# Four single context transfers, x turned ahead of the last value tile, and queries evicted ahead of a DMA issue, in a four-stage cross-attention kernel

## The diff under test

Three parts. The context comes in four transfers, one per slice, each with a semaphore of its own, and TensorE does 3, 2 and 1 identity products (`busy`) before it waits for slice 1, 2 and 3, where it did 2 before slice 1 alone. In the list, N(0) stands ahead of V(0, 2) where it stood behind it. ScalarE evicts the high part of a query before it issues the transfer of query n + 3, where it issued it first. The amount of work is the same, but for four identity products.

```diff
--- before.py
+++ after.py
@@ -78,7 +78,7 @@
 
 
 def _work():
-    o = [("K", 0), ("K", 1), ("LN", 0)] + [("V", 0, t) for t in range(KT)] + [("N", 0), ("Q", 0), ("Q", 1)]
+    o = [("K", 0), ("K", 1), ("LN", 0), ("V", 0, 0), ("V", 0, 1), ("N", 0), ("V", 0, 2), ("Q", 0), ("Q", 1)]
     for n in range(NHEAD):
         quad, j = divmod(n, QH)
         h = n % H0
@@ -323,7 +323,7 @@
 
         raw_loaded = [sem(f"raw_loaded{i}") for i in range(RAW)]
         part_loaded = {(i, j): sem(f"part_loaded{i}_{j}") for i, load in enumerate(LOADS) for j in range(len(load) - 1)}
-        ctx_loaded = sem("ctx_loaded")
+        ctx_loaded = [sem(f"ctx_loaded{k}") for k in range(C - 1)]
         q_loaded = [sem(f"q_loaded{i}") for i in range(QRING)]
         vrow_loaded = sem("vrow_loaded")
         row_loaded = [sem(f"row_loaded{i}") for i in range(ROWSLOTS)]
@@ -377,8 +377,8 @@
                 eng.wait_ge(raw_loaded[i % RAW], 16 * (i // RAW + 1))
 
         def context_loaded(eng, k):
-            if k == 0:
-                eng.wait_ge(ctx_loaded, 16)
+            if k < C - 1:
+                eng.wait_ge(ctx_loaded[k], 16)
             else:
                 loaded(eng, "ctxT")
         plain = lambda name, k, lo, n: slot(name)[:, k * D + lo:k * D + lo + n]
@@ -466,11 +466,11 @@
                     sp.dma_start(rowbuf[i % ROWSLOTS][:, :], d["rows"][i:i + 1, :].broadcast_to((SQ, D))
                                  ).then_inc(row_loaded[i % ROWSLOTS], 16)
 
-                def load_context(k, n):
-
-                    part = slice(k * SKP, (k + n) * SKP)
+                def load_context(k):
+
+                    part = slice(k * SKP, (k + 1) * SKP)
                     sp.dma_start(slot("ctxT")[:, part], d["ctxT"][:, part]).then_inc(
-                        raw_loaded[0] if k + n == C else ctx_loaded, 16)
+                        ctx_loaded[k] if k < C - 1 else raw_loaded[0], 16)
 
                 def load_piece(n):
 
@@ -482,15 +482,16 @@
                     sp.dma_start(qraw[:, n, :], d["qw"][n]).then_inc(q_loaded[n], 16)
 
 
-                load_context(0, 1)
+                load_context(0)
                 load_piece(0)
-                load_context(1, C - 1)
-                sp.wait_ge(ctx_loaded, 16)
+                for k in range(1, C):
+                    load_context(k)
+                context_loaded(sp, 0)
                 load_piece(1)
                 loaded(sp, ORDER[0][1:])
                 load_piece(2)
                 sp.dma_start(cols[:, :], d["cols"]).then_inc(cols_loaded, 16)
-                context_loaded(sp, 1)
+                context_loaded(sp, C - 1)
                 load_piece(3)
                 loaded(sp, ORDER[1][1:])
                 load_piece(4)
@@ -578,8 +579,8 @@
                     bank_turn(pe, ("K", n))
                     for k in range(C):
                         if n == 0:
-                            if k == 1:
-                                busy(2, xbank)
+                            if k:
+                                busy(4 - k, xbank)
                             pe.wait_ge(ctx_split, k + 1)
                         mm = products(pe, unit_bank(("K", n))[:, 0:SKB], part(f"K{quad}", j, k * P, P),
                                       c.at(slice(None), k, slice(0, SKB)), k == 0, k == C - 1)
@@ -956,13 +957,12 @@
 
                 def Q(n):
                     unit_done(act, ("Q", n))
-                    if n + QRING < NHEAD:
-
-                        act.dma_start(qraw[:, n % QRING, :], d["qw"][n + QRING]).then_inc(q_loaded[n % QRING], 16)
                     if n >= 2:
                         act.wait_ge(s_done, n - 1)
                     nc.scalar.activation(q.high[:, n % 2, :], unit_bank(("Q", n))[:, 0:SQ], ACT.Identity,
                                          bias=qcols[:, n:n + 1]).then_inc(proj_high, 1)
+                    if n + QRING < NHEAD:
+                        act.dma_start(qraw[:, n % QRING, :], d["qw"][n + QRING]).then_inc(q_loaded[n % QRING], 16)
                     if n == 1:
                         act.wait_ge(brow_done, C + 1)
                         nc.scalar.copy(brow[:, 0:D], xbank[0:KW, :]).then_inc(brow_out, 1)
```

## What the kernel has to compute

```python
def _cross_attention(q_in, kv_in, wq, bq, wk, bk, wv, bv, wo, bo, bias_k, bias_v):
    qh = (q_in @ wq + bq).reshape(b, q_len, H, K)
    kh = (kv_in @ wk + bk).reshape(b, t, H, K)
    vh = (kv_in @ wv + bv).reshape(b, t, H, K)
    kh = jnp.concatenate([kh, jnp.broadcast_to(bias_k, (b, 1, H, K))], axis=1)
    vh = jnp.concatenate([vh, jnp.broadcast_to(bias_v, (b, 1, H, K))], axis=1)
    logits = jnp.einsum('bqhk,bthk->bhqt', qh, kh) / scale
    weights = jax.nn.softmax(logits, axis=-1)
    ctx = jnp.einsum('bhqt,bthk->bqhk', weights, vh).reshape(b, q_len, H * K)
    return ctx @ wo + bo

def _forward(x, xf_1, xf_2, ...):                 # L0; xf_1 and xf_2 are both the context
    x = x + _cross_attention(_layer_norm(x, ln1_scale, ln1_offset), xf_1, ...)
    x = x + _cross_attention(_layer_norm(x, ln2_scale, ln2_offset), xf_2, ...)
    h = _layer_norm(x, ln_mlp_scale, ln_mlp_offset)
    return x + jax.nn.gelu(h @ w_fc1 + b_fc1, approximate=False) @ w_fc2 + b_fc2

x = _L0_xattn_ref(x, ctx_2048, ctx_2048, ...)
x = _L1_xattn_ref(ctx_2048, x, mask, ...)         # 16 heads of 32 over context and x, MLP
x = _L2_xattn_ref(x, ctx_2048, mask, ...)         # 32 heads of 16, 8 key heads, layer norm
x = _L3_xattn_ref(x, ctx_2048, ...)               # one head of 512
```

## Baseline

| what | value |
|---|---|
| time, median of 3 runs (lowest, highest) | 437.25 us (436.63, 437.39) |
| profiled execution, its own time | 437.5 us |
| its span, slowest core (all cores) | 435.7 us (431.9 to 435.7) |
| TensorE products busy, whole span | 412.8 us, 95% |
| VectorE, ScalarE, GpSimd busy | 255.6 us 59%, 228.3 us 52%, 82.9 us 19% |
| products of K(0), k = 1 start | 9.63 us |
| first piece of K(1): low part, start and length | 10.42 us, 0.69 us |
| last product of V(0, 2) starts | 24.09 us |
| Q(0) and Q(1) on TensorE, start | 27.12 us |
| S(0), T(0) on TensorE, start | 29.55 us, 37.41 us |
| DMA share of the 16 engines, 16 to 24 us and 44 to 60 us | 1.02, 0.51 |

### Its profile

How to read it: one execution, slowest core, us unless ns; L and a number is a source line. 1 busy time by engine, 2 the same in 40 slices (tenths; PEclk the granted TensorE clock), 3 DMA queues, 4 the chain that set the end, 5 groups by cost and what they waited for, 6 DMA issues and landing times.

```text
span 435.7 us, 8089 instructions; the slowest of 8 cores (431.9 to 435.7 us)
## 1 busy us (share of the span) xinstructions
PE 412.8 (95%) x2933; PEld 360.4 (83%) x2933; DVE 255.6 (59%) x561; ACT 228.3 (52%) x560; POOL 82.9 (19%) x142
## 2 busy tenths in 40 slices
PE   5989999999998999999999999999889999898896
PEld 5868999999987889999989989988558987666884
DVE  2557676565678466656657646555774454885321
ACT  4545474455567454644556546645674363995210
POOL 1602242231433023312314220001003001000000
PEclk8799999999999999999999999999999999999999
DMA  6999653464345253534442251887502599400200
GB/s 185 272 317 335 206 158 121 138 216 137 139 147 177 65 145 122 156 129 153 145 145 98 98 193 51 272 287 242 191 2 96 134 332 286 160 2 10 90 2 21
DMA packets 15127, 67.26 MB, mean 154 GB/s; under 512 B 1704, under 2 KB 2184, under 8 KB 8816
## 3 DMA queue, kind: packets, MB, share of 16 engines
q1 hardware_dynamic: 10642, 58.77, 42.0%
q10 hardware_dynamic: 4446, 7.97, 6.3%
HBM read 66.50 MB, written 0.23 MB: 153 GB/s over the span
## 4 chain that ended last, share of the span: by engine, by line
PE 79%; ACT 8%; DVE 5%; DMA 4%; issue 2%; POOL 1%; ACTq 0%; SPq 0%; DVEq 0%
PE bank_proj L250 11%; PE bank_proj L252 11%; PE bank_proj L251 11%; PE bank_proj L606 6%; PE bank_o L638 5%; ACT ps L1067 3%; PE bank_x L250 3%; PE bank_x L252 3%; PE bank_x L251 3%; PE bank_proj L539 3%; PE bank_o L668 3%; PE bank_s L668 2%; PE bank_t L623 2%; DMA raw<-in_block 2%; PE bank_o L779 2%
## 5 line engine op out<-in xcount | busy, mean ns | idle before, releaser
L1161 DVE TENSOR_TENSOR piece_low<-raw,piece_high 128x512 fp32r<-128x512 f32 x100 | 71.6, 737 | 16.5 <-ACT piece_high L905 16.5
L1544 POOL TENSOR_SCALAR p<-p,rinv 112x376 f32<-112x376 f32 x32 | 39.2, 1226 | 166.5 <-DVE rinv L1261 166.5
L905 ACT CAST piece_high<-raw 128x512 fp32r<-128x512 f32 x100 | 59.2, 616 | 10.6 <-DMA raw<-in_block 10.5
L250 PE MATMUL bank_proj<-ctxT_high,piece_high 128*128 128x376 f32 (+1 forms) x144 | 49.7, 345 | 2.9 <-DVE ctxT_low L1267 2.0
L252 PE MATMUL bank_proj<-ctxT_high,piece_low 128*128 128x376 f32 (+1 forms) x144 | 49.4, 343 | 0.0
L251 PE MATMUL bank_proj<-ctxT_low,piece_high 128*128 128x376 f32 (+1 forms) x144 | 49.3, 342 | 0.0
L250 PE MATMUL bank_proj<-vblock_high,ctxT_high 128*126 128x512 f32 (+1 forms) x120 | 46.2, 385 | 0.4 <-DVE vblock_low L1161 0.4
L252 PE MATMUL bank_proj<-vblock_high,ctxT_low 128*126 128x512 f32 (+1 forms) x120 | 45.8, 382 | 0.0
L251 PE MATMUL bank_proj<-vblock_low,ctxT_high 128*126 128x512 f32 (+1 forms) x120 | 45.8, 382 | 0.0
L943 ACT ACTIVATE kT_high<-bank_proj,cols 128x375 fp32r<-128x375 f32 x32 | 18.3, 572 | 40.4 <-PE bank_proj L252 40.4
L1161 DVE TENSOR_TENSOR vblock_low<-raw,vblock_high 128x512 fp32r<-128x512 f32 x38 | 31.3, 831 | 11.1 <-ACT vblock_high L905 11.1
(11 more groups left out here) (214 smaller groups left out, 864.1 us busy)
## 6 DMA issues: line engine op xcount, KB each, us to landing
raw<-in_block SPq DMA_DIRECT2D x32, 1024.0 KB, 6.7
qraw<-in_qw ACTq DMA_DIRECT2D x29, 256.0 KB, 4.0
raw<-in_m0up SPq DMA_DIRECT2D x4, 1024.0 KB, 5.9
raw<-in_m1up SPq DMA_DIRECT2D x4, 1024.0 KB, 10.6
raw<-in_block SPq DMA_DIRECT2D x8, 256.0 KB, 4.5
row<-in_rows SPq DMA_DIRECT2D x8, 224.0 KB, 11.1
raw<-in_l1q SPq DMA_DIRECT2D x1, 1024.0 KB, 7.2
raw<-in_l1kl SPq DMA_DIRECT2D x1, 1024.0 KB, 9.3
```

Source lines behind the costliest of these rows:

```text
L250: pe.matmul(out, sh, mh, start=first, stop=False)
L905: nc.scalar.copy(split_piece(u)[0], raw_piece(u)).then_inc(w_high, 1)
L1161: nc.vector.tensor_tensor(low, raw_piece(u), high, ALU.subtract).then_inc(w_split, 1)
L1544: nc.gpsimd.tensor_scalar(p[:, n % 2, 0:SKB], p[:, n % 2, 0:SKB], rinv[:, n % 2:n % 2 + 1], None, ALU.mult).then_inc(p_normed, 1)
```

## Forecast, written ahead of the run

TensorE, busy 95% of the span, was taken to bound the kernel. Context 0.6, turn 1.2 and eviction 0.4 us summed to 2.2 us, so 435.0 us, range 432.4 to 436.8.

## On the chip

The edit cost 0.7% of the run time.

The change made the kernel slower: 440.64 us against 437.32 us in the same series, and a ratio of 1.007 (95% interval 1.0048 to 1.0092), about 3.1 us. These two medians are of all runs; every other time and ratio in this document leaves out the runs in which a die of the chip was disturbed, and then the changed kernel took 439.4 to 441.4 us (median 439.9 of five) and the kernel before 436.6 to 437.4 us (median 437.1 of four). The profiled execution took 439.38 us, the lowest of them, with a span of 437.6 us on its slowest core, core 4; the cores lie between 432.3 and 437.6 us.

What follows compares the result with a forecast made beforehand.

Steps and rivals of the forecast that it cites:

- A gain made in the first 40 us carries to the end.: Whole kernel: TensorE, busy 95% of the span, hardly waits from about 44 us, so earlier gains last; no size.
- Freed from featT (the turned x), VectorE still reaches the first maximum earlier.: Before S0: VectorE gains despite copying the value tile and splitting two pieces first; part of the turn's net 1.2 us.
- The context's slices in transfers of their own: Kernel start: single slices let early products run while slice 3 is under way; half of six counted, about 0.6 us.
- some core would keep the low clock: 10 to 16 us: smaller gaps may spare up to 2.4 us, but some of eight cores probably stays low; none counted.
- Turning x ahead of the last value tile: Before the first query: the value tile behind the turn covers the 1.2 us wait for featT; net 1.2 us.
- The query's eviction ahead of a DMA issue: Q0 to S0 and layer two's start: the 0.40 us issue leaves the way; about 0.4 us.
- The sum, 2.2 us: Whole kernel: context 0.6, turn 1.2 and eviction 0.4 us together, giving 435.0 us.
- The strongest way to the other side: Slices and value pieces: slice 3 about 1 us later, another core at low clock, no earlier pieces; 438.3 us; slower 0.07.

## Looking back

### Why the prediction was wrong

The forecast was 435.0 us, faster by 2.2 us. The kernel became slower by about 3.1 us (ratio 1.007, 1.0048 to 1.0092). Against the kernel before as it ran in two later series (medians 438.0 and 438.2 us), the changed kernel's median of 439.9 us is 1.7 to 1.9 us more.

**The main cause.** The changed kernel reaches its first softmax earlier than a 1 MB block of weights lands. ScalarE and VectorE work through fixed lists, and in these the casts and subtractions of three pieces of that block stand ahead of the first maximum and exponential. None of those pieces is needed before the work on the third head. On the slowest core ScalarE waits 4.04 us for the block, which lands at 32.63 us, and TensorE waits 4.5 us before it turns the first probabilities. That alone only takes the lead back: the first turn of probabilities starts at 36.6 us in the mean of the cores, where it was 36.2. (Turn of probabilities means the transposition that follows each softmax.) The loss comes behind it: six of eight cores then run at a lower granted clock (0.61 to 0.79 from 36 to 44 us, of the levels 1.2 and 2.4 GHz), and from the first turn to the first values' products they need 7.3 to 8.4 us instead of 5.7. Two runs show the cause directly. With the same transfers, but those casts moved behind the third query, the kernel took 434.7 us, ratio 0.9924 (0.9904 to 0.9945). There the block landed no earlier than in the changed kernel (31.7 us in the mean, against 31.1), and the first turn of probabilities still came at 32.9 us. With the casts left in place and 0.67 MB of bias rows issued behind the block, it took 435.15 us, ratio 0.9928 (0.9901 to 0.9954); the block then landed at 27.6 us. In the kernel before, moving the same casts brought the first turn of probabilities only 1.1 us forward, where in the changed kernel it brought 3.7.

**Step by step.**

- "A gain made in the first 40 us carries to the end." This is the step that failed. It holds behind 44 us: from the first values' products to the end the kernels before and after and all six variants took 391.4 to 392.2 us in the mean. It does not hold inside the 40 us. There the DMA engines were full in the kernel before (share 0.94 to 1.02 from 10 to 44 us), and the block was issued at 17.0 to 17.1 us in the mean before and after the change: an earlier TensorE does not make it land earlier. With the lists as they are, the block sets when the first softmax can start. With x turned behind the last value tile again, the first query product came 1.1 us later and the first turn of probabilities at the same time (36.59 and 36.58 us).
- "Freed from featT (the turned x), VectorE still reaches the first maximum earlier." Wrong, and for the same reason. The forecast took VectorE's list as work that is ready. Three subtractions in it, 0.6 us each, were work that waits for the block: the maximum starts at 33.7 us in the mean of the cores, where it was 33.4.
- The context's slices in transfers of their own, 0.6 us and perhaps the clock: right as a wait removed, but too small, since the clock was counted at nothing. With x turned behind the tile again, so that this part alone acted ahead of it, the first query product came at 24.55 us in the mean where the kernel before had 25.72, 1.2 us earlier. TensorE's wait of 2.0 us for the second slice fell to 0.2 us, and with four transfers and the added identity products no core was at the low clock from 6 to 16 us, where five had been (0.66 to 0.83). With the context back in two transfers four cores were low again. I had held that some core would keep the low clock. One did lose it later, at 16 to 20 us (0.57), behind 1.9 us of waits for value pieces; it came to the block late, waited 0.5 us and ended among the fastest (433.1 us).
- Turning x ahead of the last value tile, 1.2 us: right as a wait removed, 1.1 us at the first query product. The query's eviction ahead of a DMA issue, 0.4 us: not confirmed, and not run alone. The wait before the first scores was 0.5 us after 0.4, since the low part of the query now stands behind a copy and two subtractions on VectorE. Even with the casts out of the way in both kernels, first query product to first turn of probabilities took 9.6 us without the change and 9.7 with it. And where layer two starts, nothing of it shows beyond the 0.2 us by which the two kernels differ in the mean from the first values' products to the end (391.9 and 391.7 us).
- The sum, 2.2 us: where the block is out of the way the three parts give as much, but in part by luck, as the context gave more than its term and the eviction nothing that shows. With the casts behind the third query in both kernels, the mean span was 432.9 us without the change and 430.7 with it. That is one execution of each, and the two times, 437.96 and 434.7 us, differ by more.
- The strongest way to the other side named full DMA queues and the low clock, at 438.3 us. It looked at the wrong pieces, the value pieces, and at the wrong mechanism, slices that land late. The last slice landed at 8.0 us in the mean of the cores, earlier than the three together before (8.5). And the block landed at 31.1 us with the context in four transfers and at 31.0 with two.

**How the loss divides.** In the mean of the cores of the profiled executions, the changed kernel is 2.3 us ahead at the first query product, 0.4 us behind at the first turn of probabilities and 1.7 us behind at the first values' products. The 0.4 us go with the block, which landed at 31.1 us in the mean where it had landed at 30.5. Why it did stays open. It landed at 30.5 and 30.9 us in the two traces without the change, and at 31.0 to 31.7 us in the five that have all or part of it and the bias rows ahead of the block; how far two executions of one kernel differ was not measured. The last 1.3 us are clock. Identity products put into the idle stretch bear this out: the first turn of probabilities came no earlier, two cores instead of six lost the clock, and the time was 438.7 us instead of 439.9 (ratio 1.0014, 1.0003 to 1.0025). The Trainium skill states in "TensorE: Matmul & The Clock Gate", Part 1: The HAM clock gate, What's actually happening: "the default state is throttled, and activity releases the throttle". The trace agrees on six of the eight cores of that run; two lost the clock in spite of the products.

Over its five runs the changed kernel's span is 436.0 us in the mean of the cores, and over the 23 runs of the kernel before in the two later series it is 434.2, so that 1.7 us are lost, as much as at the first values' products. The 3.1 us are more because the kernel before was faster beside the changed one (median 437.1 us of four runs) than in the later series (438.0 and 438.2). Why that is so stays open.

**What the rows before could have told.** The page's core, the slowest, showed no wait of ScalarE for a transfer from 24 to 44 us. It was slowest because it had lost the clock at the start, and so it came late to the block. The faster cores of the same execution, which stood where the change would bring all of them, already waited: 0.44 us on core 0 for this block, 0.9 us before the first turn of probabilities. A look at them would have shown that the slack was already gone.

### What to carry to other kernels

Before counting a gain ahead of a stretch in which DMA is full, find the transfer that the stretch waits for and when it lands, on the fastest core and not the slowest: that core shows what the others will meet once they are sped up. In a fixed order of work per engine, a cast that waits for a late transfer holds up everything behind it; put the work whose data is there first, and issue early what is needed early. Where TensorE's idle time gathers in one stretch, add what the clock may cost behind it: 1.6 to 2.7 us here, behind single waits of 1.8 to 4.5 us and not on every core that had one.

### What the runs showed of the hardware

- In the changed kernel one wait of 3.0 to 4.5 us before the first turn of probabilities was followed by 7.3 to 8.4 us instead of 5.7 up to the first values' products on six of the seven cores that had one; the seventh, with a wait of 3.1 us, kept its clock. With x turned behind the last value tile again, a core that had waited 3.1 us lost it, and so did one that had waited 1.8 us, while one with 2.2 us kept it. The length of the wait alone does not decide it.
- Twelve identity products (2.86 us) ahead of the first turn of probabilities, followed by an idle stretch of 1.9 to 2.2 us kept the clock on core 4 (2.2 us idle) and not on cores 0 and 3 (2.0 and 1.9 us idle).
- Moving 0.67 MB of transfers behind a block of 1 MB brought the block's landing from 31.1 to 27.6 us in the mean of the cores and the first turn of probabilities 2.9 us earlier. The block was also issued 1.5 us earlier. "DMA: Bandwidth & Descriptors" of the Trainium skill, Queues, rings and completion order, says that on each DMA engine descriptors are consumed in ring order; the trace agrees, with 12.1 us from issue to landing where the block had taken 14.0 behind 0.67 MB more.
- The same block landed 3.6 us apart on the cores of one execution of the changed kernel, at 29.1 us on core 7 and at 32.6 us on core 4; it had been issued at 15.5 and 17.6 us.
